# The order of ScalarE's and VectorE's work inside one unit of an attention stage

## What was changed

Three edits. ScalarE handles the finished item's high half ahead of the cast and the exponential of the unit instead of behind them. VectorE handles the item ahead of its cast and its maximum in the units whose number is divisible by four (those in which TensorE starts with scores), and behind them, as before, in the others. The first step of the next block's layer-norm statistics moves from head 12 to head 6 of the block, and the steps behind it, with GpSimd's power, from head 13 to head 7; the normalisation stays at head 14.

```diff
-    STATS_SLOT, NORM_SLOT = 12, 14
+    STATS_SLOT, NORM_SLOT = 6, 14
...
             def body(at, b):
                 for u in range(U):
+                    for n, kind in due(at, u):
+                        item(at, n, kind)
                     split_high(at, u + SPLIT_AHEAD)
                     exponentials(at, u + EXP_AHEAD)
-                    for n, kind in due(at, u):
-                        item(at, n, kind)
                     for n, kind in due_late(at, u):
                         item(at, n, kind)
...
                 for u in range(U):
                     j, h = divmod(u, H)
-                    split_high(at, u + SPLIT_AHEAD)
-                    largest(at, u + SCORE_AHEAD)
+                    if u % NBUF:
+                        split_high(at, u + SPLIT_AHEAD)
+                        largest(at, u + SCORE_AHEAD)
                     for n, kind in due(at, u):
                         item(at, n, kind)
+                    if u % NBUF == 0:
+                        split_high(at, u + SPLIT_AHEAD)
+                        largest(at, u + SCORE_AHEAD)
                     if h == STATS_SLOT:
                         moments(at.blocks + j + 3)
```

## The program it belongs to

```python
# bl = 128 queries; keys: left, own and right block and 128 "side" keys (sums of 16 tokens)
q = einsum('bld,dhk->blhk', x, Wq) / sqrt(dh)
k = einsum('bld,dhk->blhk', x, Wk);  v = einsum('bld,dhk->blhk', x, Wv)
side_k, side_v = projections of the sums over 16 tokens
logits = einsum('bnqhd,bnkhd->bnhqk', qb, k_cat) + bias
m = maximum(logits.max(-1), 0)
probs = exp(logits - m) / (exp(logits - m).sum(-1) + exp(-m))
y = einsum('bnhqk,bnkhd->bnqhd', probs, v_cat)
out = einsum('blhk,hkd->bld', y, Wo)
# around it: x = x + attention(layernorm(x))
```

## Baseline

| | before |
|---|---|
| median of 3 runs | 2183.3 us (2181.14 to 2184.2) |
| profiled execution, its own time | 2185.48 us |
| span of its profile | 2183.8 us |
| TensorE matmul busy | 2045.1 us (94%) |
| ScalarE busy | 1938.7 us (89%) |
| VectorE busy | 1795.9 us (82%) |
| GpSimd busy | 1393.7 us (64%) |
| mean granted TensorE clock | 0.993 |

### Its profile

One profiled execution on the slowest core, in us unless ns is written; L12 is line 12 of the kernel. 1 busy time (PEld: TensorE's weight loads), 2 busy tenths in 40 slices (PEclk: granted clock), 3 DMA queues, 4 the chain that ended last, 5 costly groups with the idle time before them and its releaser, 6 DMA issues. The chain is left out here.

```text
span 2183.8 us, 77479 instructions
## 1 busy us (share of the span) xinstructions
PE 2045.1 (94%) x30286; PEld 1566.4 (72%) x30286; DVE 1795.9 (82%) x4646; ACT 1938.7 (89%) x4210; POOL 1393.7 (64%) x1455
## 2 busy tenths in 40 slices
PE   5999979999999999999999999999999999979999
PEld 3666657777777777777777778777777777746666
DVE  7999967888888788888878888888888888867776
ACT  5899958999999899999989999998999999969997
POOL 2444436777777677777767777776777777722221
PEclk9999989999999999999999999999999999989999
DMA  7888837999999899999999999999999999959898
GB/s 210 155 156 151 160 59 129 167 170 172 171 175 171 132 173 166 172 174 171 173 146 162 172 171 169 173 171 159 147 174 174 168 174 176 167 85 176 180 179 181
DMA packets 1341581, 355.54 MB, mean 163 GB/s; under 512 B 1321760, under 2 KB 1340192, under 8 KB 1341216
## 3 DMA queue, kind: packets, MB, share of 16 engines
q1 hardware_dynamic: 1341216, 350.59, 100.4%
HBM read 14.68 MB, written 8.39 MB: 11 GB/s over the span
## 5 line engine op out<-in xcount | busy, mean ns | idle before, releaser
L1013 POOL TENSOR_TENSOR probs_split<-probs,probs_split 128x512 f16<-128x512 f32 (+1 forms) x1026 | 1149.7, 1128 | 400.2 <-DVE probs_split L1366 278.4
L1286 ACT ACTIVATE probs<-probs,minus_max 128x512 f32<-128x512 f32 (+1 forms) x1027 | 719.1, 700 | 93.1 <-DVE minus_max L1354 86.8
L1354 DVE CUSTOM_DVE_ANT_0 probs<-score_ps,mask,neg_qk_scale 128x512 f32<-128x512 f32 (+1 forms) x1028 | 732.5, 721 | 48.6 <-PE score_ps L1125 48.3
L1147 PEld LDWEIGHTS y_ps<-v_parts,probsT 128*128 128x128 f16 x11904 | 463.3, 98 | 97.8 <-DMA probsT<-probs_split 27.4
L1147 PE MATMUL y_ps<-v_parts,probsT 128*128 128x64 f16 x11904 | 514.1, 193 | 16.9 <-DMA probsT<-probs_split 14.6
L1302 ACT ACTIVATE probs_split<-probs 128x512 f16<-128x512 f32 (+1 forms) x770 | 470.3, 611 | 19.1 <-DMA probsT<-probs_split 7.0
L1122 PE MATMUL score_ps<-k_parts,q_parts 64*128 64x384 f16 (+3 forms) x2604 | 378.3, 286 | 41.6 <-DVE k_parts L1346 20.8
L1125 PE MATMUL score_ps<-k_parts,q_parts 64*128 64x384 f16 (+3 forms) x2604 | 378.7, 286 | 0.0
L1122 PEld LDWEIGHTS score_ps<-k_parts,q_parts 64*128 64x128 f16 x2604 | 193.8, 94 | 159.8 <-DVE minus_max L1354 55.5
L1054 PE MATMUL item_ps<-b_xT,wk_split 128*128 128x128 f16 x3168 | 221.3, 220 | 1.9 <-DVE v_parts L1346 1.5
L1054 PE MATMUL item_ps<-wo_split,yT_parts 128*128 128x256 f16 x1560 | 213.8, 274 | 6.2 <-DVE v_parts L1346 4.7
(11 more groups left out here) (172 smaller groups left out, 3432.3 us busy)
## 6 DMA issues: line engine op xcount, KB each, us to landing
probsT<-probs_split SPq DMA_TRANSPOSE x1025, 3.9
out_x<-x_resident SPq DMA_DIRECT2D x64, 128.0 KB, 2.1
x_resident<-in_L_attn_x SPq DMA_DIRECT2D x56, 128.0 KB, 2.7
h_a<-in_L_ffn_w_up SPq DMA_DIRECT2D x1, 1024.0 KB, 5.8
scratch_a<-in_L_ffn_w_down SPq DMA_DIRECT2D x1, 1024.0 KB, 8.1
x_resident<-in_L_attn_x SPq DMA_DIRECT2D x2, 512.0 KB, 9.4
raw_q_a<-in_L_attn_Wq SPq DMA_DIRECT2D x1, 1024.0 KB, 11.8
raw_k_a<-in_L_attn_Wk SPq DMA_DIRECT2D x1, 1024.0 KB, 11.8
```

The costliest lines, as they stand in the source:

```text
L1013: nc.gpsimd.tensor_tensor(parts_of[ring(at, v)][:, LO, low_columns(place_of(at, v))], probs[v % NBUF][:, cols], parts_of[ring(at, v)][:, H ...
L1147: last = nc.tensor.matmul(out, pt[ring(at, v)][:, low * a + t, :], vr[:, slot, b, h * DH:(h + 1) * DH], start=(n == 0), stop=(n == len(pas ...
L1286: nc.scalar.activation(probs[v % NBUF][:, cols], probs[v % NBUF][:, cols], ACT.Exp, bias=bias[:, j % 2, h:h + 1], scale=-1.0, accum_out=su ...
L1354: nc.vector.tensor_tensor_reduce(out=probs[v % NBUF][:, cols], in0=score_ps[v % NBUF][:, cols], in1=mask_of(at, v), scale=w.neg_qk_scale[: ...
```

## Measured

The edit hardly moved the run time (-0.27%).

The kernel after takes 2180.9 us (median of 20 runs), the kernel before 2185.43 us (20 runs beside them). The ratio is 0.9973 with a 95% interval of 0.9963 to 0.9982: 0.27% faster, which is 5.9 us of 2185.4, a small gain that is clear of noise (the two medians by themselves lie 4.5 us apart). The forecast was 2,156 us.

A forecast was written before the change was run, and what follows sets the result against it. Waits on the ring of TensorE, ScalarE and VectorE were taken to bound the attention part. No busy time goes; half of TensorE's 54 us, 27 us, comes back, giving 2,156 us, range 2,120 to 2,188.

The forecast's parts named there:

- the ring of waits through the row maxima: Attention: TensorE, ScalarE and VectorE pass work round in fixed orders; ScalarE waits 55.8 us, TensorE 35.2 per 1,000 for maxima.
- No engine is simply full: Attention, about 1,540 of 2,184 us: in 400 us TensorE is busy 384, ScalarE 369, VectorE 333; hand-offs lose the time.
- High halves come 0.7 to 1.2 us sooner: VectorE's low half starts 0.7 us earlier without one exponential ahead of the high half, 1.2 us where a cast was ahead too.
- half of 54 us: TensorE's 35.2 us wait for maxima per 1,000, scaled by 1.54 to the attention part; half expected back, 27 us.
- were to vanish mostly: VectorE's waits for high halves of k, v and q, 120 us per 1,000, would mostly go, but off the path.
- The other side: ScalarE's early high half blocks casts and exponentials: 102 us over 64 blocks, mostly swallowed by 86 us of waits; about 2,200 us.
- VectorE's low half can lead in every fourth unit: In every fourth attention unit VectorE's low half goes first, as the maximum needs fresh scores anyway; no separate size given.

## Looking back

### Why the prediction had the direction right and the size wrong

It was forecast that the change makes the kernel faster, from about 2,183 to 2,156 us; measured was 2180.9 us, a ratio of 0.9973 (0.9963 to 0.9982), which is 5.9 us of 2185.4. **The main cause: the change did loosen the ring of waits through the row maxima, but right behind it stood the DMA transposes of the probabilities.** With the DMA turning six instead of eight 128x128 tiles of a head (that work left out), the changed kernel took 2145.7 us (ratio to the unchanged one 0.9826, 0.9801 to 0.9850), while the old kernel with the same cut stayed at 2184.7 us (0.9998, 0.9989 to 1.0007). So with the DMA relieved the change is worth 39 us, and with the DMA as it is 5.9; the rest is lost in waiting for turned tiles.

Point by point:

- **No engine is simply full, so only the waits on the ring of TensorE, ScalarE and VectorE count.** This step failed. It looked at these three engines and left out the DMA share that stood beside them: the packets took 1.11 times the time of the 16 DMA engines. From 900 to 1700 us both kernels had a packet of the transposes under way in all but about 19 us of 800; with the six tiles the idle time was 93 us in the changed kernel and 121 in the old one. The waits of the old kernel gave little hint of it: its value weight loads waited just 13.7 us in 1,000 for the DMA. That became 42.6 when the maxima let go.
- **High halves come 0.7 to 1.2 us sooner, the waits for the maxima fall, and half of 54 us comes back.** The mechanism was right, and the fall larger than assumed: the scores' weight loads waited 35.2 us in 1,000 before and 4.7 after, ScalarE's exponentials 55.8 and 17.3. But 27 us at the end was the term that missed: it took for granted that TensorE's wait disappears, and it moved to another operand (42.6 us for turned probabilities). VectorE's waits for the high halves of k, v and q, 119.7 us in 1,000, were to vanish mostly; with ScalarE's edit alone 10.2 were left, with the two other edits beside it 57.3.
- **The other side, ScalarE held by TensorE's items.** It was priced at 102 us, mostly swallowed by ScalarE's present waits. The waits for k items and for turned y rose from 4.0 and 3.4 to 29.8 and 18.6 us in 1,000, while those for maxima fell by 38.5. That these late casts cost the gain is not borne out: GpSimd's subtraction behind each cast, shortened by 0.49 us, brought nothing, and with six tiles turned the changed kernel gained 1.5% while ScalarE still waited 22.1 us in 1,000 for k items. Putting the cast ahead of the high half did not help either: the DMA waits vanished (1.6 us in 1,000), but the maxima were late again (66.9 us before the scores' weight loads), and the kernel took 2242.8 us. That run alone does not separate the two effects.
- **VectorE's low half can lead in every fourth unit, as the maximum there waits for fresh scores anyway.** True only with ScalarE's edit beside it. Then it fills a wait: 88.9 us in 1,000 for fresh scores with ScalarE's edit alone, 3.9 with the whole change. With ScalarE's high half still behind cast and exponential, this order and the moved statistics took 2410.0 us, 10.3% more than the kernel before, 0.88 us in each group of four heads. ScalarE's edit alone took 2181.9 us (ratio 0.9983, 0.9970 to 0.9995); whether the other edits add anything to it isn't resolved, and the statistics were not tried alone.
- **Two causes that look guilty and aren't.** VectorE's cast rose from 414 to 740 ns; with half of its columns cast by a reduction in 415 ns, the kernel took 2183.8 us, no gain. GpSimd's subtraction, cut from 1.16 to 0.67 us a head, left the value weight loads' waits for the DMA at 40.5 us in 1,000 and the time at 2186.9 us, though VectorE's cast was back at 423 ns there.
- **What stays open.** Whether the transposes hold the kernel by how many can be moved in a given time, or by the time that each takes to land. That 0.49 us less delay ahead of the DMA helped nothing speaks for the former; but a quarter less data also lowered the median time to landing from 3.9 to 3.1 us, and in single microseconds up to 287 GB/s were moved, where the mean was 165.

### What to carry to other kernels

A wait that is removed is worth only the distance to the next limit, so before pricing it, look for the resource that is busy throughout without anybody waiting long for it; here that was the DMA, with a share of 1.1. To find what a reordering is worth by itself, lighten the suspected next limit in both kernels and compare: with fewer tiles turned the two kernels were 1.7% apart instead of 0.3%. And edits to two engines' orders can depend on each other: VectorE's new order, harmless beside ScalarE's, cost 10% without it (the moved statistics were in both).

### What the runs showed of the hardware that was not expected

- VectorE's float32 to float16 cast of 128x512 in SBUF took 0.40 to 0.42 us in all 137 cases from 700 to 1700 us in the kernel before, when GpSimd was idle. In the kernel after, each of the 138 casts began during a GpSimd subtraction and ended 0.28 us behind the end of it; 133 of them, begun 0.44 to 0.51 us ahead of that end, took 0.70 to 0.79 us. In the timeline of the kernel after:

```profile
1005.07 1.16 POOL L1013 TENSOR_TENSOR probs_split<-probs,probs_split 128x512 f16<-128x512 f32 x1 [0.55 <-ACT probs_split L1302]
...
1005.78 0.73 DVE L1366 CAST probs_split<-probs 128x512 f16<-128x512 f32 x1
```

The normalisation (tensor_scalar, SBUF to SBUF) rose from 501 to 979 ns in the mean; in the kernel after each of the 41 began during a GpSimd instruction and ended 0.15 us behind it. The Trainium skill, page "SBUF — State Buffer", section "Who interferes with whom", says that a VectorE copy, cast or tensor_scalar in a two-port mode and a GpSimd instruction exclude one another for the whole instruction; the trace agrees, as none of the 138 casts ended before the subtraction that it had begun in. The low halves, which read PSUM, stayed at 0.69 us before and after, and the reduction that cast 128x256 took 411 to 421 ns in all 161 cases beside a busy GpSimd.
- With eight tiles a head the DMA engines moved 165 to 166 GB/s over 1,000 us in both kernels, nearly all of it transposes (162.7 and 163.0 of 165.4 and 165.6 MB), with no more than 179 and 181 in any fortieth of it. In stretches of one microsecond up to 287 GB/s were seen in the kernel before (860 to 900 us).
